# Layer 0's destination scores stored from ScalarE's DMA queue, and their landing watched six groups behind SP's loads

### What does this kernel compute?

```python
h = jnp.maximum(_layernorm(x), 0.0)
x = x + L0(h)        # L0, cut:
    h = (x @ W).reshape(N, H, D)                    # N = 50000 rows, H = 4, D = 32
    a_src = jnp.einsum('nhd,hd->nh', h, att_src)    # source scores
    a_dst = jnp.einsum('nhd,hd->nh', h, att_dst)    # destination scores
    e = leaky_relu(a_src[src] + a_dst[dst], 0.2)    # edges, and a self loop of each node
    # softmax of e by destination, weighted sum of h[src]
h = jnp.maximum(_layernorm(x), 0.0)
x = x + L1(h)        # typed attention, not touched
```

### What was edited?

`store_own` goes from SP's list to ScalarE's, at the same lag of four, behind the store of the rows; `own_landed` on SP goes from lag five to lag six. Nothing else is changed.

```diff
@@ project_nodes, block.sync
-                def store_own(b):
-                    wait(sp, drows_done, b)
-                    sp.dma_start(parts_of(d["AD"], b.at(ROWS)), drows[b.slot(4)][:, :, :]).then_inc(own_st[b.slot(4)], 16)
-
                 def own_landed(b):
                     wait(sp, own_st, b, 16)
                     sp.sem_inc(landed, 1)
-                staged(sp, (0, load), (4, store_own), (5, own_landed))
+                staged(sp, (0, load), (6, own_landed))
@@ project_nodes, block.scalar
-                staged(act, (0, root), (1, normalise), (2, turned), (3, store))
+
+                def store_own(b):
+                    wait(act, drows_done, b)
+                    act.dma_start(parts_of(d["AD"], b.at(ROWS)), drows[b.slot(4)][:, :, :]).then_inc(own_st[b.slot(4)], 16)
+                staged(act, (0, root), (1, normalise), (2, turned), (3, store), (4, store_own))
                 all_landed(act, rows_st, 16)
```

### What does the profiler show before the change?

How to read it: one execution, slowest core, us unless ns; L and a number is a source line. 1 busy time by engine, 2 the same in 40 slices (tenths; PEclk the granted TensorE clock), 3 DMA queues, 4 the chain that set the end, 5 groups by cost and what they waited for, 6 DMA issues and landing times. The chain is left out here.

```text
span 3866.0 us, 58192 instructions
## 1 busy us (share of the span) xinstructions
PE 2788.4 (72%) x15606; PEld 2390.3 (62%) x15606; DVE 2727.4 (71%) x7459; ACT 1119.7 (29%) x2425; POOL 2591.6 (67%) x2565
## 2 busy tenths in 40 slices
PE   4666666615656649999999996777777777777774
PEld 2444444413333339999999996776667767666764
DVE  5555555526777769999999985866667676676665
ACT  2223232201111136666666660111111111111111
POOL 2454454567777457777777745777777777777775
PEclk8666666655555569999999998988888888888886
DMA  3333333224544358888888964333333333333331
GB/s 100 70 71 73 73 70 76 71 44 97 111 108 108 92 167 251 257 257 254 253 256 255 257 200 126 111 95 97 100 98 97 100 96 95 101 97 95 98 101 32
DMA packets 467672, 493.84 MB, mean 128 GB/s; under 512 B 91393, under 2 KB 348706, under 8 KB 467379
## 3 DMA queue, kind: packets, MB, share of 16 engines
q1 hardware_dynamic: 224466, 214.52, 19.0%
q0 software_dynamic: 87808, 173.73, 18.7%
q10 hardware_dynamic: 155232, 103.58, 8.6%
HBM read 290.41 MB, written 210.64 MB: 130 GB/s over the span
## 5 line engine op out<-in xcount | busy, mean ns | idle before, releaser
L1359 PE MATMUL e_psK<-WE,e_kTm 128*128 128x128 f32 x6272 | 860.7, 307 | 0.4 <-DVE e_prod L1168 0.4
L1359 PEld LDWEIGHTS e_psK<-WE,e_kTm 128*128 128x128 f32 x6272 | 854.0, 224 | 3.8 <-issue 0.9
L955 POOL DMA_INDIRECT n_t<-scratch_T,n_idx x392 | 568.8, 1451 | 231.3 <-issue 166.6
L376 POOL DMA_INDIRECT ecol<-scratch_AD,dcol x392 | 381.8, 974 | 401.5 <-SPq L289 302.2
L1021 PE MATMUL n_psQ<-WN_hi,n_hi 128*128 128x384 f32 x1568 | 538.0, 343 | 29.8 <-DVE n_lo L944 27.0
L1162 DVE SCALAR_TENSOR_TENSOR e_kTm<-e_et,e_psT 128x512 f32<-128x512 int32 x784 | 476.7, 678 | 114.4 <-PE e_psT L1349 114.0
L1021 PE MATMUL n_psQ<-WN_hi,n_lo 128*128 128x384 f32 x1568 | 528.1, 337 | 0.0
L1021 PE MATMUL n_psQ<-WN_lo,n_hi 128*128 128x384 f32 x1568 | 528.0, 337 | 0.0
L1133 POOL DMA_INDIRECT e_kv<-scratch_KV,scol x392 | 376.8, 961 | 163.7 <-issue 119.1
L1142 POOL DMA_INDIRECT out<-e_mean,sidx x392 | 390.3, 996 | 134.4 <-issue 110.5
L541 POOL DMA_INDIRECT e_srow<-scratch_HA,scol x392 | 372.1, 949 | 135.7 <-issue 121.2
(11 more groups left out here) (227 smaller groups left out, 5133.3 us busy)
## 6 DMA issues: line engine op xcount, KB each, us to landing
n_x<-in_x SPq DMA_DIRECT2D x196, 256.0 KB
scratch_KV<-n_qkv ACTq DMA_DIRECT2D x98, 512.0 KB
scratch_HA<-n_rows ACTq DMA_DIRECT2D x98, 264.0 KB
scratch_T<-e_out SPq DMA_DIRECT2D x98, 264.0 KB
n_ha<-scratch_HA SPq DMA_DIRECT2D x98, 264.0 KB
n_nt<-in_nt_flat SPq DMA_DIRECT2D x98, 256.0 KB, 3.6
out<-n_x SPq DMA_DIRECT2D x98, 256.0 KB
scratch_QX<-n_x SPq DMA_DIRECT2D x98, 256.0 KB
```

The lines of the kernel that those rows point to most:

```text
L376: pool.indirect_dma_start(keep["ecol"][:, t, :], None, d["AD"][:, :], bass.IndirectOffsetOnAxis(ap=keep["dcol"][:, t:t + 1], axis=0)).then ...
L955: pool.indirect_dma_start(t0[b.slot(4)][:, g, :], None, d["T0"][:, :], bass.IndirectOffsetOnAxis(ap=idx[b.slot(4)][:, g:g + 1], axis=0)).t ...
L1359: mm = pe.matmul(psK[:, g, :], kTm[n % 2][:, t, g * P:(g + 1) * P], keep["WE"][:, t, :], start=(t == 0), stop=(t == ETYPES - 1))
```

### What were the times without the change?

| | |
|---|---|
| median of 3 runs | 3866.57 us |
| the profiled execution's own time, its span | 3867.65 us, 3866.0 us |
| `project_nodes`: first and last count in `landed` | 54.6 us, 787.8 us |
| its last gather ends; the next phase's first gather starts | 810.1 us, 821.0 us |
| busy from 400 to 600 us: PE, VectorE, ScalarE, GpSimd | 135.1, 115.5, 59.2, 100.5 us |
| granted TensorE clock and DMA from 400 to 600 us | 0.66; 74 GB/s |

### Faster or slower?

The kernel now needs 6.5% less time.

The changed kernel takes 3613.33 us (median of 4 runs, 3610.99 to 3614.59) where the kernel before took 3865.68 us in the runs beside it: a ratio of 0.9346, 95% interval 0.9330 to 0.9363, 252 us less. The profiled execution took 3613.36 us, its span is 3611.5 us.

The account below looks back on a forecast made before the run. SP's in-order list paced layer 0's projection, with loads behind late scores. Over 98 groups, 2.9 us of waiting less 0.2 to 0.6 gave about 2.3 us a step, 225 us at best, likeliest near 215: 3652 us, range 3622 to 3705.

Parts of the forecast that it names:

- The side on which time might be lost: Layer 0's projection: ScalarE, waiting in order for scores, delays VectorE and TensorE 3 us a step, near 3,900 us; slower: 0.02.
- the next bound: Layer 0's projection: step falls from 7.71 to 5.3 us, between VectorE's 5.1, GpSimd's 4.9 and TensorE's 5.5.
- the charge: Layer 0's projection: 0.2 to 0.6 us a step given to TensorE or GpSimd out of 2.9 us of waiting removed.
- this way out: Layer 0's projection: TensorE's 5.5 us a step would be less if its granted clock rises as it gets denser; unsized.

### Why the prediction held in its mechanism and missed in its size

It had the direction and the cause right, and the size too small: 3652 us in a range of 3622 to 3705 was forecast, 3613 measured.

**The cause: right, and shown.** The prediction said that SP's in-order list paced the phase: the store of group n-4's scores stood in front of the load of group n+1, so that the load began only near the end of VectorE's step n. Undoing the two halves of the change told them apart. With only the watch moved to six groups, the store staying where it was, the kernel took 3858.42 us, 1.0009 of the kernel before run beside it, and VectorE still waited 251.5 us for loads. With only the store moved, the kernel took 3621.74 us and the phase ended 4.9 us behind that of the full change, out of a gain of 252.9. And with the store left on SP's queue but five groups behind the loads, the watch six behind, the kernel took 3613.45 us and the phase ended within 1.0 us of the full change. (The kernel before ran 11 us faster beside these three than beside the full change; of the 252 us this leaves 233 and 241 to the last two by their own comparison.) So the main cause of the 252 us is that loads of `x` no longer stand behind a wait for scores that VectorE makes late in the step in progress: its 263.9 us of waiting for loads went to none. ScalarE's queue was only one place to put the store.

**The waits that remain: right.** The prediction said that SP would be left with a wait for a landing two steps old, which would not delay the loads. SP now waits 391.0 us for those landings, more than VectorE had ever lost, and VectorE waits for no load. The side on which time might be lost, ScalarE held up by the scores so that VectorE and TensorE wait for it, did not come: VectorE's scaling waits for ScalarE's roots 6.2 us in all, 5.3 before.

**The step that failed: the price of the next bound.** The prediction took the step to fall to 5.3 us, a value between VectorE's 5.1 without its wait, GpSimd's 4.9 and TensorE's 5.5. It then took away 2.9 us of waiting a step and gave 0.2 to 0.6 us of it back to TensorE or GpSimd. That leaves 2.3 to 2.7 us, but it went on with 2.3 alone and called its 225 us the best case, and it went down to 215 with no row behind the last 10. The step measured 4.96 us on average, from 7.56: 2.60 us, over 97 steps 252.1 us. Of the charge only 0.12 us a step was owed (263.9 less 252.1 is 11.8 us):

- TensorE: its 5.5 us from transposes to count had been read in a step at a granted clock of 0.50, the lower level of 1.2 GHz. After the change the same chain took 3.7 us in a step at 1.00, the upper level of 2.4 GHz, and 4.95 in the next one at a mean of 0.66; both are under VectorE's 5.09. Over 80 steps in the middle of the loop the chain took 4.33 us on average and 5.44 at most, where it had averaged 5.34. Over the phase TensorE's busy share rose from 504 of 795 us to 391 of 542, and the granted clock from 0.67 to 0.83. VectorE waited 3.2 us for TensorE in the whole phase. The prediction named this way out and did not price it.
- GpSimd: 4.9 us a group was forecast, 5.12 measured (56.0 to 557.5 us, 98 groups). Nothing in the loop waits for it, so it charges the loop nothing; but the next phase waits for its last gather, and behind its first one it waited only 5.5 us for counts (34.8 in all, less 29.3 before it). So the end of the phase now hangs on GpSimd's own gathers, with the loop's 4.96 us just under them. With half of the gathers left out the loop's last count came 13.1 us earlier and the next phase 30.3 us.
- VectorE: it got back nearly all of its wait. In place of the 11.8 us that it did not get back its busy time rose by 8.2 us, and its one-hot instructions lengthened from means of 347 and 250 ns to 392 and 307.

The rows of TensorE's steps, the one before the change first (columns: the stretch's us, busy us and count of PE, PEld, VectorE, ScalarE, GpSimd, granted clock, DMA share, GB/s):

```profile
609.60:617.20 7.60, 5.52 (x16) 3.31 (x16) 4.57 (x24) 2.35 (x8) 3.86 (x4) 0.50 0.32 74
```

```profile
304.50:309.80 5.30, 3.37 (x16) 1.96 (x16) 4.73 (x24) 2.35 (x8) 3.97 (x5) 1.00 0.42 107
309.80:314.80 5.00, 4.82 (x16) 3.12 (x16) 4.58 (x24) 2.34 (x8) 3.81 (x4) 0.66 0.44 113
```

**The range failed by its lower end.** It stopped at 3622 us, a gain of 244 us, which fits the whole wait less the smallest charge, 0.2 us a step. The row's own bound was the wait that could vanish, 263.9 us; a range down to 3602 would have been worked out from it, and would have held.

### What carries over to other kernels?

Read each engine's list as one line in which a wait holds up every DMA issue behind it, and ask of each wait in front of a load how many steps ago its event happened; here moving the store one place further behind took 3613.45 us, and moving it to another engine 3613.33. When such a wait vanishes, take its whole row as the bound of the gain, and subtract only what the next engine in the loop itself needs; TensorE's durations read at its lower granted clock were no floor here. An engine behind the loop does not lengthen the loop's step, but its own row of work bounds the end of the phase: with GpSimd's gathers nearly without a gap, a faster loop alone would, by these rows, bring hardly more (no run shows it).

### What did the runs show of the hardware?

VectorE's one-hot instructions are slower where a gather of GpSimd ends beside them. Their medians are the same before and after the change (345 and 246 ns before, 346 and 246 after); what rose is the number of long ones. After the first 60 us, 141 of 364 wide one-hots took over 0.4 us and 105 of 364 narrow ones over 0.3 us, where the kernel before had 5 and 7 of 368; each of these long ones overlaps the end of a gather or lies within 0.1 us of it. One such place, in the changed kernel:

```profile
305.86 1.04 POOL L372 DMA_INDIRECT ecol<-scratch_AD,dcol  x1 [0.30 <-issue]
306.00 0.24 DVE L336 TENSOR_SCALAR n_hot_part<-seq,part 128x98 bf16<-128x98 f16 x1
306.16 0.34 DVE L338 TENSOR_SCALAR n_hot_low<-seq,low 128x512 bf16<-128x512 f16 x1
...
306.42 0.50 DVE L336 TENSOR_SCALAR n_hot_part<-seq,part 128x98 bf16<-128x98 f16 x1
306.57 0.47 DVE L338 TENSOR_SCALAR n_hot_low<-seq,low 128x512 bf16<-128x512 f16 x1
```

So the means depend on how gathers and one-hots fall in time, and not on the number of gathers alone: with only the store moved, and as many gathers, they were 371 and 276 ns (75 and 55 long ones); with two of the four gathers of a group taken out, 365 and 266. In that last kernel the loop ran 13.1 us faster over 97 steps, so this contention is real time. The gathers' mean hardly moved, 974 to 971 ns.

The Trainium skill's page SBUF — State Buffer says in "Who interferes with whom" that VectorE and GpSimd share a pair of SBUF ports, that a `tensor_scalar` in a two-port mode takes it, and that whichever comes second is held up altogether. The trace agrees in that these `tensor_scalar` instructions lengthen while the 725 ns `n_rows` addition stays at 724, and that here it is VectorE that pays; the copy into `n_drows` lengthens too, from a mean of 169 to 191 ns. It does not show a block for the length of a gather: the two one-hots at 306.00 and 306.16 us lie inside the gather above and took their usual time. Which of them run in a two-port mode no run here shows.

The same 16 KB store took SP 350 ns to issue and ScalarE 504 ns (medians of the lines' views). On ScalarE it was issued at 305.56 us beside the copy of the transposed rows at 305.58, and the engine then waited 2.43 us for VectorE before its next root.
